# A mixture-of-experts kernel: later row loads on ScalarE and a deeper queue of weight transfers on SyncE

## Chip, cores and metric

One core of a Trainium2 chip. The metric is the device time in microseconds of one execution; the median of three runs is compared. Lower is better.

## The reference

Inputs are `x` (4 x 256 x 256, so 1024 tokens of 256 values), a context `ctx` (4 x 256 x 64) and the weights. All arithmetic is float32.

```
x = x + tanh(g_xattn) * (0.6 * sigmoid(si + sj + b) + 0.4 * layernorm(x))   # si, sj: ctx @ W
n = layernorm(x)
scores = sigmoid(n @ w_router)                       # 32 experts in 8 groups of 4
sfc = scores + corr_bias                             # best 4 groups by the sum of their top 2,
topk_idx = top 6 experts of those groups by sfc      # then the best 6 experts
routed = sum over the 6 of scores[e] * (silu(n @ gate_w[e]) * (n @ up_w[e])) @ down_w[e]   # inner size 176
shared = silu(n @ sh_gate_w) * (n @ sh_up_w) @ sh_down_w                                   # inner size 352
x = x + tanh(g_ffn) * (routed + shared)
```

1024 tokens with 6 experts each are 6144 pairs of a token and an expert.

## The kernel before

The kernel has three stages, written out engine by engine with semaphores.

**Front (0 to about 68 us).** Inputs come in on SyncE's queue (L269 to L278). The first residual, both layer norms, the router and the choice of experts run on VectorE, ScalarE and TensorE; the shared expert runs beside them. The tokens are in eight blocks of 128. GpSimd (`place`, L397) scatters every normalized row six times, once for each of its experts, into `rows_dram`, a table in HBM ordered by expert: 48 indirect transfers of 128 rows, the first 24 (blocks 0 to 3) counted by `s_scat`, the rest by `s_rest`. A table `tiles` says for each tile of 128 pairs which expert it has and at which row it begins. Full tiles that the first 24 scatters fill come first, then those that need all scatters, and last the tiles that are not full; the last two bits of an entry say what the tile's load must wait for (`s_placed`, L250). The tiles that are not full read zero rows too, which SyncE writes behind all weights (`guard`, L307).

**Expert loop (64 tiles, four rounds of 16 turns).** Each tile's rows are loaded from `rows_dram` into one of eight buffers (`xg`, four of them lie in `rows`), and then, in turn t:
- TensorE (`iteration`, L724) transposes the rows of tile t+2 (`transpose_x`, L690), multiplies tile t+1 with the gate and up weights (`gate_up`, L696), transposes the hidden values of tile t (L704), and multiplies tile t-1 with the down weights (`down`, L710).
- ScalarE (`turn`, L535) copies the transposed rows of t+2 (L511), takes silu of t+1 (L516), issues the loads that `FETCH` gives to this turn, and scales the result of t-1 into `y` (L525). `y` has 16 buffers: eight in `xnT`, then `scores`, `chosen`, `key` and `mark`, and four in `rows`.
- VectorE (`turn`, L1042) copies, gates, and takes the weight and the row numbers of tile t+1 (`take`, L1029, which counts `s_taken`).
- GpSimd (`add`, L403) sends each result to HBM by an indirect transfer that adds it to one of two sums. Even tiles go to one sum, odd tiles to the other, so each add waits for the one two before it (L409).

Who loads the tiles: ScalarE tiles 0 to 3 ahead of the loop, SyncE tiles 4 to 7, ScalarE tiles 8 to 31 inside its turns, SyncE tiles from 32 on as buffers come free. `FETCH` maps a tile to the turn in which ScalarE issues its load. A load (L244) waits for the scatters that it needs and for its buffer, and what stands behind it on ScalarE waits too.

**Weights.** The expert weights, 17 MB, stay in SBUF. They come in eight batches of four experts, each batch in three transfers of 704 KB (down, gate, up), all on SyncE's queue (`weights`, L280). `weights_there` waits for one transfer, and with the last of a batch it raises `s_ready` by four, on which TensorE waits in the first round (L737). Six batches are issued first, then SyncE waits for the table and the first 24 scatters, issues the loads of tiles 4 to 7, and goes on with batches 6 and 7, then with the zero rows.

```
            def weights(i, part):
                n = 3 * i + part
                if n >= FLOW:
                    weights_there(n - FLOW)
```

**End.** SyncE reads both sums back after the last add of each (L335 to L340), VectorE adds them to x (L1065, L1071), and the result is stored.

Of the kernel before, what the change touches and what calls it, by code (L numbers as in the profile page):

```python
# [19 lines left out]
ROUND = 16  # L20
XRING = 8
# [7 lines left out]
def gated_xattn_moe(nc, x, ctx, g_xattn, g_ffn, w_adj, b_adj, w_router, corr_bias, gate_w, up_w, down_w,  # L29
                    sh_gate_w, sh_up_w, sh_down_w, out):  # L30
    B, N, H = x.shape
    D = ctx.shape[2]
    E, _, M = gate_w.shape
    T = B * N
    J = T // P
    HALVES = N // P
    K = H // P
    I = 2
# [14 lines left out]
    REST = 16 * (J - JH) * TOPK  # L53
    BATCH = E // 8

    FETCH = {t: t - XRING + (t > XRING) for t in range(XRING, 2 * ROUND)}
    SEGS = 3

    SOON = E - BATCH

    FLOW = 3
    GUARDS = 8
    AHEAD = 6

# [6 lines left out]
    with ExitStack() as stack:  # L71
# [6 lines left out]
        def sem(name):  # L78
            return stack.enter_context(nc.semaphore(name))
# [129 lines left out]
        s_xin = [sem(f"s_xin{b}") for b in range(B)]  # L209
        s_ctx, s_wadj, s_gates, s_cb, s_wr, s_shw = (sem(n) for n in  # L210
            ("s_ctx", "s_wadj", "s_gates", "s_cb", "s_wr", "s_shw"))
        s_expw = [sem(f"s_expw{i}_{part}") for i in range(8) for part in range(3)]
        s_ready = sem("s_ready")
        s_const, s_clear = sem("s_const"), sem("s_clear")
        s_guard = [sem(f"s_guard{i}") for i in range(GUARDS)]
# [24 lines left out]
        def load_last(eng):  # L240

            return eng.value_load(last_i[0:1, 0:1], min_val=LEAST - 1, max_val=ROUNDS - 2) + 1

        def load(eng, t, s, all_placed=False):  # L244

            v = eng.value_load(tiles[1:2, bass.ds(t, 1)], min_val=0, max_val=4 * (E // 2 * PAIR - P) + SEGS - 1)
            at = v >> 2
            known = isinstance(t, int)
            if not all_placed:
                eng.wait_ge(s_placed, (v & 3) + 1)  # L250
                eng.sem_inc(s_passed, 1)
            if not known or t >= XRING:
                eng.wait_ge(s_xT, t - (XRING - 1))
                if not known:
                    eng.sem_inc(s_passed, 1)
                eng.wait_ge(s_taken, t - (XRING - 1))
                if not known:
                    eng.sem_inc(s_passed, 1)
            eng.dma_start(xg[s % XRING], rows_dram[bass.ds(at, P), :]).then_inc(s_load[s % XRING], 16)

        @block.sync
        def _(sp):
            def weights_there(n):

                sp.wait_ge(s_expw[n], 16)
                if n % 3 == 2:
                    sp.sem_inc(s_ready, BATCH)

            sp.dma_start(ctx_sb, ctx.rearrange("b (h p) d -> p (b h) d", p=P)).then_inc(s_ctx, 16)  # L269
            for b in range(B):  # L270
                sp.dma_start(xs[:, b * HALVES:(b + 1) * HALVES, :],
                             x_rows[:, b * HALVES:(b + 1) * HALVES, :]).then_inc(s_xin[b], 16)
            sp.dma_start(cb[:, :], corr_bias.partition_broadcast(P)).then_inc(s_cb, 16)
            sp.dma_start(wr[:, :, :], w_router.rearrange("(p k) e -> p k e", k=K)).then_inc(s_wr, 16)
            sp.dma_start(sgate[:, :, :], sh_gate_w.rearrange("(p k) m -> p k m", k=K)).then_inc(s_shw, 16)
            sp.dma_start(sup[:, :, :], sh_up_w.rearrange("(p k) m -> p k m", k=K)).then_inc(s_shw, 16)
            for i, c in enumerate(CHUNKS):
                sp.dma_start(sdown[0:c.stop - c.start, i, :], sh_down_w[c, :]).then_inc(s_shw, 16)  # L278

            def weights(i, part):  # L280
                n = 3 * i + part
                if n >= FLOW:
                    weights_there(n - FLOW)
                es = slice(i * BATCH, (i + 1) * BATCH)
                if part == 0:
                    sp.dma_start(wd[:, es, :, :].rearrange("p e i c -> p e (i c)"),
                                 down_w[es].rearrange("e (p i) c -> p e (i c)", i=I)).then_inc(s_expw[n], 16)
                else:
                    if i == 7 and part == 1:
                        sp.wait_ge(s_x1, J)  # L290
                        sp.wait_ge(s_shy, J)
                    sp.dma_start(wgu[:, es, part - 1, :, :].rearrange("p e k m -> p e (k m)"),
                                 (gate_w, up_w)[part - 1][es].rearrange("e (p k) m -> p e (k m)", k=K)).then_inc(s_expw[n], 16)

            for i in range(AHEAD):
                for part in range(3):
                    weights(i, part)

            sp.wait_ge(s_tiles, 1)
            sp.wait_ge(s_scat, 16 * JH * TOPK)  # L300
            for t in range(XRING // 2, XRING):
                load(sp, t, t)
            for i in range(AHEAD, 8):
                for part in range(3):
                    weights(i, part)

            def guard(i):  # L307

                es = slice(i * E // 2 // GUARDS, (i + 1) * E // 2 // GUARDS)
                if i >= 2:  # L310
                    sp.wait_ge(s_guard[i - 2], 16)
                sp.dma_start(rows_dram[0:E // 2 * PAIR, :].rearrange("(e q) c -> q e c", q=PAIR)[T:T + P, es, :],
                             zeros[:, :].unsqueeze(1).to_broadcast([P, E // 2 // GUARDS, ROW])).then_inc(s_guard[i], 16)

            sp.wait_ge(s_const, 3)
            for n in range(24 - FLOW, 24):
                weights_there(n)
            for i in range(GUARDS):
                guard(i)
            for i in range(GUARDS - 2, GUARDS):  # L320
                sp.wait_ge(s_guard[i], 16)
            sp.wait_ge(s_placed, 2)
            sp.sem_inc(s_placed, 1)

            last = load_last(sp)
            with sp.Fori(2, ROUNDS) as i:
                with sp.If(i < last + 1):
                    for s in range(ROUND):
                        load(sp, i * ROUND + s, s, all_placed=True)

            sp.wait_ge(s_gu, last * ROUND + ROUND)
            sp.sem_inc(s_passed, 1)
            for i in LEFT:
                for s in [s for s in range(ROUND) if INTO[s] == i]:
                    sp.wait_ge(s_add[s], (last + 1) * 16)  # L335
                    sp.sem_inc(s_passed, 1)
                for b in range(B):
                    js = slice(b * HALVES, (b + 1) * HALVES)
                    sp.dma_start(sums[i][:, js, :],
                                 sums_dram[i][0:T, :].rearrange("(j p) c -> p j c", p=P)[:, js, :]).then_inc(s_sums[i][b], 16)  # L340
            for b in range(B):
                sp.wait_ge(s_fin, b + 1)
                sp.dma_start(out_rows[:, b * HALVES:(b + 1) * HALVES, :],
                             xs[:, b * HALVES:(b + 1) * HALVES, :]).then_inc(s_out, 16)
            sp.wait_ge(s_out, 16 * B)

        @block.gpsimd
        def _(pool):
# [8 lines left out]
            def number(to, pattern, base, channel):  # L357

                n = math.prod(size for _, size in pattern)
                chain(pool.iota(iota_i[0:to.shape[0], 0:n], pattern=pattern, base=base, channel_multiplier=channel))  # L360
                chain(pool.tensor_copy(to, iota_i[0:to.shape[0], 0:n]))
# [76 lines left out]
        def _(act):  # L438
# [96 lines left out]
            def turn(i, s, left=ROUND, old=2, fetch=()):  # L535
                t = i * ROUND + s
                if left > 2:
                    copy_xT(t + 2, s % 2)
                if left > 1:
                    silu(t + 1, (s + 1) % 2)  # L540
                for n in fetch:
                    load(act, n, n % ROUND)
                if s:
                    scale_y(t - 1, s - 1, old > 0, i)
                elif old:
                    scale_y(t - 1, ROUND - 1, old > 1, i - 1)

            for i in range(2):
                for s in range(ROUND):
                    turn(i, s, left=2 * ROUND, old=i, fetch=[n for n in FETCH if FETCH[n] == i * ROUND + s])  # L550
            last = load_last(act)
# [549 lines left out]
```

## Time and profile before

| | us |
|---|---|
| median of 3 runs | 280.91 |
| lowest and highest run | 277.37, 281.61 |
| the profiled execution | 277.37 |
| its span | 275.5 |
| TensorE busy | 222.5 (81%) |
| GpSimd busy | 157.7 (57%) |
| VectorE busy | 123.2 (45%) |
| ScalarE busy | 86.5 (31%) |

The rows that follow are from one profiled execution. A row of the timeline is: start in us, duration in us, engine, line, operation, written tensor <- read tensors, count, and in brackets the idle time of the engine just before it and what the profile takes for its end. A name with q (ACTq, SPq) is an engine's queue of issued transfers. The row "DMA to landing" gives the shortest, median and longest time from issue to landing of the transfers in a window. PEclk is the granted clock of TensorE as a share of full speed.

### The profile page before, as it was taken

The page shows a single profiled execution, that of the slowest core. Times are in us where ns is not written, and L with a number is a line of the kernel's source. Part 1 is how long each engine was busy: PE and PEld are TensorE (multiplying, and loading weights), DVE is VectorE, ACT ScalarE, POOL GpSimd, SP SyncE. Part 2 cuts the span into 40 slices and gives each one's busy share as a digit, 9 for nine tenths or more (in the row PEclk, how much of TensorE's full clock was granted, in tenths as well). Part 3 has the DMA queues.
Part 4 walks back from the last instruction along what each step waited for, and adds up shares of the span by engine and source line. Part 5 has one row for each costly group of instructions (what it writes and reads, how often), then busy time and mean ns, then how long its engine had stood idle before and what let it go on. Part 6 is the DMA issues. An engine that isn't in the chain of part 4 may idle for free.

```text
span 275.5 us, 5126 instructions
## 1 busy us (share of the span) xinstructions
PE 222.5 (81%) x1055; PEld 174.3 (63%) x1056; DVE 123.2 (45%) x517; ACT 86.5 (31%) x237; POOL 157.7 (57%) x145
## 2 busy tenths in 40 slices
PE   7929989977079999999999999999999999920000
PEld 6918778855047777777777777777777777710000
DVE  3578988895003344334444444444344434400025
ACT  3234421110023444443444344434444444310000
POOL 6024677777777342644556656666655666766600
PEclk9775999997658999999999999999999999985555
DMA  5999999999999999999777677775666655555587
GB/s 156 257 237 211 399 312 296 299 324 351 289 390 315 321 231 252 202 200 258 123 106 158 98 125 116 117 117 98 120 122 108 103 97 58 57 57 57 53 216 265
DMA packets 41854, 52.84 MB, mean 192 GB/s; under 512 B 5576, under 2 KB 36648, under 8 KB 41832
## 3 DMA queue, kind: packets, MB, share of 16 engines
q1 hardware_dynamic: 25080, 30.59, 38.5%
q0 software_dynamic: 12128, 17.86, 36.0%
q10 hardware_dynamic: 4624, 4.15, 5.8%
q8 instruction: 8, 0.13, 0.2%
q14 instruction: 14, 0.11, 0.2%
HBM read 31.31 MB, written 21.27 MB: 191 GB/s over the span
## 4 chain that ended last, share of the span: by engine, by line
PE 70%; DMA 15%; DVE 5%; issue 3%; POOL 2%; ACT 2%; ACTq 2%; SPq 1%; POOLq 0%
PE pG L696 29%; PE pY L710 20%; PE pG L634 6%; PE pX L690 5%; PE pH L704 5%; DMA sum_dram<-rows,idx 3%; DMA xg<-rows_dram 3%; DMA badj<-in_L_xattn_b_dram 2%; DMA rows_dram<-rows,row_i 2%; PE pH L600 2%; DMA wgu<-sum_dram 2%; PE pY L645 2%; POOL rows_dram L400 1%; DMA sum_dram<-chosen,idx 1%; DMA sum_dram<-xnT,idx 1%
## 5 line engine op out<-in xcount | busy, mean ns | idle before, releaser
L696 PE MATMUL pG<-wgu,sdown 128*128 x256 | 89.2, 472 | 1.1 <-ACT sdown L511 0.7
L412 POOL DMA_INDIRECT sum_dram<-xnT,idx x32 | 49.6, 1551 | 39.7 <-DMA sum_dram<-xnT,idx 17.9
L710 PE MATMUL pY<-wd,sup 88*128 x256 | 66.0, 380 | 0.1
L400 POOL DMA_INDIRECT rows_dram<-rows,row_i x48 | 47.1, 981 | 19.9 <-issue 13.8
L1027 DVE COPY sup<-pH 88x256 f32<-88x256 f32 x64 | 26.9, 421 | 67.6 <-PE pH L704 67.6
L696 PEld LDWEIGHTS pG<-wgu,sdown 128*128 128x128 f32 x256 | 45.0, 196 | 15.9 <-issue 2.7
L710 PEld LDWEIGHTS pY<-wd,sup 88*128 88x128 f32 x256 | 43.5, 190 | 3.9 <-issue 0.5
L412 POOL DMA_INDIRECT sum_dram<-rows,idx x16 | 24.8, 1547 | 13.7 <-issue 4.2
L516 ACT ACTIVATE sgate<-pG 128x176 f32<-128x176 f32 x64 | 20.3, 317 | 35.0 <-PE pG L696 34.7
L704 PEld LDWEIGHTS pH<-ident,sgate 128*88 128x88 f32 x128 | 20.6, 162 | 15.8 <-issue 0.6
L511 ACT ACTIVATE sdown<-pX 128x256 f32<-128x256 f32 x64 | 24.1, 376 | 19.1 <-PE pX L690 18.4
L525 ACT ACTIVATE xnT<-pY,wt 128x256 f32<-128x256 f32 x32 | 15.1, 473 | 30.8 <-PE pY L710 13.1
L704 PE MATMUL pH<-ident,sgate 128*88 128x128 f32 x128 | 24.8, 276 | 0.0
L1023 DVE TENSOR_TENSOR sgate<-sgate,pG 128x176 f32<-128x176 f32 x64 | 20.7, 323 | 5.7 <-ACT sgate L516 5.6
L690 PE MATMUL pX<-ident,xg 128*128 128x128 f32 x64 | 13.5, 294 | 8.6 <-DMA xg<-rows_dram 8.6
L690 PEld LDWEIGHTS pX<-ident,xg 128*128 128x128 f32 x64 | 12.5, 198 | 11.4 <-issue 9.0
L1065 DVE TENSOR_TENSOR xs<-xs,wgu 128x512 f32<-128x512 f32 x4 | 2.7, 692 | 25.5 <-DMA wgu<-sum_dram 25.5
L634 PE MATMUL pG<-xnT,sgate 128*128 128x256 f32 (+1 forms) x48 | 13.8, 414 | 0.3 <-DVE wgu L925 0.3
L1033 DVE COPY wt<-xg 128x1 f32 x32 | 4.9, 154 | 19.7 <-issue 12.2
L690 PEld LDWEIGHTS pX<-ident,rows 128*128 128x128 f32 x64 | 12.5, 195 | 1.5
L645 PE MATMUL pY<-sdown,wgu 128*128 128x256 f32 (+1 forms) x48 | 12.8, 423 | 0.6 <-DVE wgu L925 0.6
L634 PE MATMUL pG<-xnT,sup 128*128 128x256 f32 (+1 forms) x48 | 13.2, 400 | 0.0
(166 smaller groups left out, 240.4 us busy)
## 6 DMA issues: line engine op xcount, KB each, us to landing
wd<-in_L_ffn_down_w_dram SPq DMA_DIRECT2D x8, 704.0 KB
wgu<-in_L_ffn_gate_w_dram SPq DMA_DIRECT2D x8, 704.0 KB, 12.8
wgu<-in_L_ffn_up_w_dram SPq DMA_DIRECT2D x8, 704.0 KB, 11.8
rows<-rows_dram SPq DMA_DIRECT2D x20, 144.5 KB, 2.3
xg<-rows_dram ACTq DMA_DIRECT2D x16, 144.5 KB, 5.8
rows_dram<-zeros SPq DMA_DIRECT2D x8, 289.0 KB, 5.2
xg<-rows_dram SPq DMA_DIRECT2D x16, 144.5 KB, 2.4
sum_dram<-zeros POOLq DMA_DIRECT2D x2, 1152.0 KB, 13.4
```

Source lines behind the costliest of these rows:

```text
L400: pool.indirect_dma_start(rows_dram[:, :], bass.IndirectOffsetOnAxis(ap=row_i[:, j, k:k + 1], axis=0), rows[:, j, :], None).then_inc(done, 16)
L412: pool.indirect_dma_start(sums_dram[INTO[s]][:, :], bass.IndirectOffsetOnAxis(ap=idx[:, s:s + 1], axis=0), y[s], None, compute_op=ALU.add) ...
L511: nc.scalar.activation(xT[:, par, :, :].rearrange("p k t -> p (k t)"), pX[par][:, 0:K * P], ACT.Copy).then_inc(s_xTc, 1)
L516: nc.scalar.activation(sg[:, par, :], pG[par][:, 0:M], ACT.Silu).then_inc(s_silu, 1)
L634: ins = nc.tensor.matmul(pG[u % 2][0:m, i * GROUP * P:(i + 1) * GROUP * P], w[:, k, c], xnT[:, k, b * GROUP * P:(b + 1) * GROUP * P], star ...
L645: ins = nc.tensor.matmul(pY[j % 2][:, 0:H], sh[0:m, b % 2, i, (j % GROUP) * P:(j % GROUP + 1) * P], sdown[0:m, i, :], start=(i == 0), stop ...
L690: ins = nc.tensor.transpose(pX[par][:, k * P:(k + 1) * P], xg[s][:, 0:H].rearrange("t (p k) -> t k p", k=K)[:, k, :], ident[:, :])
L696: ins = nc.tensor.matmul(pG[par][:, 0:2 * M].rearrange("t (g m) -> t g m", g=2), xT[:, par, k, :], wgu[:, bass.ds(e, 1), :, k, :].rearrang ...
L704: ins = nc.tensor.transpose(pH[par][0:MI, i * P:(i + 1) * P], h[:, par, :].rearrange("t (p i) -> t i p", i=I)[:, i, :], ident[:, :])
L710: ins = nc.tensor.matmul(pY[par][:, 0:H], hT[0:MI, par, i, :], wd[:, bass.ds(e, 1), i, :], start=(i == 0), stop=(i == I - 1))
L1023: V.tensor_tensor(h[:, par, :], sg[:, par, :], pG[par][:, M:2 * M], ALU.mult).then_inc(s_h, 1)
L1027: V.tensor_copy(hT[0:MI, par, :, :].rearrange("p i t -> p (i t)"), pH[par][0:MI, 0:I * P]).then_inc(s_hTc, 1)
```

## The change

`FETCH` puts the loads of tiles 9 to 31 into later turns: tile t in turn t-4 up to tile 16 (before: t-7), then between t-5 and t-6. The weights get one semaphore per batch instead of one per transfer, and SyncE waits by batches: it issues batch i and then waits for batch i-2, where before each transfer waited for the one three before it.

```diff
-    FETCH = {t: t - XRING + (t > XRING) for t in range(XRING, 2 * ROUND)}
+    CLOSE, WIDE = 4, 6
+    FETCH = {XRING: 0} | {t: t - CLOSE for t in range(XRING + 1, ROUND + 1)}
+    FETCH |= {t: max(t - WIDE, ROUND - CLOSE + (t - ROUND) // 2) for t in range(ROUND + 1, 2 * ROUND)}
...
-    FLOW = 3
+    LAG = 2
...
-        s_expw = [sem(f"s_expw{i}_{part}") for i in range(8) for part in range(3)]
+        s_expw = [sem(f"s_expw{i}") for i in range(8)]
...
-            def weights_there(n):
-
-                sp.wait_ge(s_expw[n], 16)
-                if n % 3 == 2:
-                    sp.sem_inc(s_ready, BATCH)
+            def weights_there(i):
+                sp.wait_ge(s_expw[i], 48)
+                sp.sem_inc(s_ready, BATCH)
...
             def weights(i, part):
-                n = 3 * i + part
-                if n >= FLOW:
-                    weights_there(n - FLOW)
...
             for i in range(AHEAD):
                 for part in range(3):
                     weights(i, part)
+                if i >= LAG:
+                    weights_there(i - LAG)
+            for i in range(AHEAD - LAG, 4):
+                weights_there(i)
 
             sp.wait_ge(s_tiles, 1)
             sp.wait_ge(s_scat, 16 * JH * TOPK)
             for t in range(XRING // 2, XRING):
                 load(sp, t, t)
             for i in range(AHEAD, 8):
-                for part in range(3):
+                weights(i, 0)
+                if i - LAG >= 4:
+                    weights_there(i - LAG)
+                for part in (1, 2):
                     weights(i, part)
...
             sp.wait_ge(s_const, 3)
-            for n in range(24 - FLOW, 24):
-                weights_there(n)
+            for i in range(8 - LAG, 8):
+                weights_there(i)
```

Each transfer of batch i then raises `s_expw[i]` instead of `s_expw[n]`.

## Rows read from the trace of the kernel before

**Rows 1.** The page: busy time of each engine over the whole span.
```profile
PE 222.5 (81%) x1055; PEld 174.3 (63%) x1056; DVE 123.2 (45%) x517; ACT 86.5 (31%) x237; POOL 157.7 (57%) x145
```

**Rows 2.** The chain of waits: start us, us, what; two pieces near the end.
```profile
241.67 0.48 ACT rows L525
242.25 3.82 DMA sum_dram<-xnT,idx
```

**Rows 3.** The timeline of GpSimd (POOL): last scatter, then adds 0, 12, 60, 63.
```profile
91.39 0.96 POOL L400 DMA_INDIRECT rows_dram<-rows,row_i  x1 [0.30 <-issue]
98.43 1.61 POOL L412 DMA_INDIRECT sum_dram<-xnT,idx  x1 [6.07 <-ACT xnT L525]
...
136.95 1.55 POOL L412 DMA_INDIRECT sum_dram<-rows,idx  x1 [0.30 <-ACT xnT L525]
...
254.06 1.55 POOL L412 DMA_INDIRECT sum_dram<-rows,idx  x1 [0.87 <-issue]
...
260.78 1.55 POOL L412 DMA_INDIRECT sum_dram<-rows,idx  x1 [0.47 <-issue]
```

**Rows 4.** The timeline of ScalarE (ACT): the load of turn 5, the result of tile 60.
```profile
97.51 0.34 ACTq L259 DMA_DIRECT2D rows<-rows_dram  x1
...
238.19 0.47 ACT L525 ACTIVATE rows<-pY,wt 128x256 f32<-128x256 f32 x1 [0.77 <-PE pY L710]
```

**Rows 5.** The timeline of TensorE (PE): two gate_ups, then the begin of turn 7.
```profile
82.01 2.55 PE L696 MATMUL pG<-wgu,sdown 128*128 x4
...
97.63 1.35 PE L696 MATMUL pG<-wgu,sdown 128*128 x4
...
99.90 0.39 PE L690 MATMUL pX<-ident,xg 128*128 128x128 f32 x2
```

**Rows 6.** Line L259 on ScalarE, loads issued 94.7-100.5, 104.7-113, 114.7-123 us.
```profile
DMA to landing us min/median/max: 7.7/7.8/8.5
...
DMA to landing us min/median/max: 5.2/5.2/5.2
...
DMA to landing us min/median/max: 3.3/3.4/3.9
```

**Rows 7.** Line L412, adds issued 97-102, 107-113, 113-124, 134-240 us.
```profile
DMA to landing us min/median/max: 8.8/8.9/9.1
...
DMA to landing us min/median/max: 4.5/4.6/4.7
...
DMA to landing us min/median/max: 4.4/5.1/5.4
...
DMA to landing us min/median/max: 3.6/3.9/4.9
```

**Rows 8.** Line L400, the 26 scatters issued from 59.5 to 91.4 us.
```profile
DMA to landing us min/median/max: 5.8/6.3/7.4
```

**Rows 9.** The timeline of SyncE's queue (SPq): weights, loads, last weights, zero rows.
```profile
72.76 0.37 SPq L292 DMA_DIRECT2D wgu<-in_L_ffn_up_w_dram  x1
74.51 4.54 SPq L259 DMA_DIRECT2D rows<-rows_dram  x4
...
100.91 0.37 SPq L292 DMA_DIRECT2D wgu<-in_L_ffn_up_w_dram  x1
112.65 16.07 SPq L312 DMA_DIRECT2D rows_dram<-zeros  x8
```

**Rows 10.** Windows: busy us (instructions) per engine, PEclk, DMA share, GB/s.
```profile
18.00:24.00 6.00, 4.72 (x17) 3.99 (x18) 4.78 (x17) 2.93 (x8) 2.96 (x3) 0.50 0.76 211
...
94.00:98.00 4.00, 4.00 (x22) 3.25 (x21) 2.00 (x8) 1.43 (x5) 0.00 (x0) 1.00 0.85 252
98.00:112.00 14.00, 14.00 (x69) 10.84 (x68) 5.29 (x21) 6.34 (x18) 6.29 (x4) 1.00 0.99 239
...
134.00:240.00 106.00, 106.00 (x510) 82.54 (x509) 46.09 (x172) 45.47 (x128) 66.93 (x44) 1.00 0.67 107
```

**Rows 11.** Windows: the first turns of the loop; columns as in rows 10.
```profile
78.00:84.00 6.00, 5.28 (x12) 3.04 (x11) 0.34 (x1) 1.08 (x3) 4.48 (x6) 0.50 1.05 384
```

More of the change, by code:

```diff
@@ L286, in weights @@
                     sp.dma_start(wd[:, es, :, :].rearrange("p e i c -> p e (i c)"),
-                                 down_w[es].rearrange("e (p i) c -> p e (i c)", i=I)).then_inc(s_expw[n], 16)
+                                 down_w[es].rearrange("e (p i) c -> p e (i c)", i=I)).then_inc(s_expw[i], 16)
                 else:
@@ L292, in weights @@
                     sp.dma_start(wgu[:, es, part - 1, :, :].rearrange("p e k m -> p e (k m)"),
-                                 (gate_w, up_w)[part - 1][es].rearrange("e (p k) m -> p e (k m)", k=K)).then_inc(s_expw[n], 16)
+                                 (gate_w, up_w)[part - 1][es].rearrange("e (p k) m -> p e (k m)", k=K)).then_inc(s_expw[i], 16)
             for i in range(AHEAD):
```

## The prediction

> **What bounds the kernel now.** I read four things in this order: the busy times, the end of the chain of waits, the timeline of GpSimd (POOL), and the landing times of the transfers. TensorE (PE) is busy 81% of the span [rows 1], and from 134 to 240 us it is busy for 106.00 of 106.00 us [rows 10], so it looks like the bound. The chain of waits agrees: it goes from the scaling of a result on ScalarE (L525) at 241.67 to an accumulating transfer of GpSimd at 242.25 [rows 2]. But look at the names. ScalarE wrote `rows` there, which is the result of tile 62; the transfer at 242.25 sends an `xnT` buffer, which is tile 55 (`y` has 16 buffers, and `xnT` are the first eight). The profile named the wrong releaser: result 55 had been there for long.
>
> The accumulating transfers (adds, L412) are the real bound. Each waits for the one two before it. Add 0 is issued at 98.43, add 12 at 136.95, add 63 at 260.78 [rows 3]. The result of tile 60 is ready at 238.19 + 0.47 = 238.66 [rows 4], and its add is issued at 254.06 [rows 3]: it lies ready for 15.4 us. So the adds form one chain from 98.43 on, and TensorE runs about 15 us ahead of them, six tiles. What shortens or lengthens that chain is read in two parts:
> - From add 12 to add 63 it takes 123.8 us, 2.43 a tile (half of a landing of 3.9 plus about 0.9 around it [rows 7]). The loop of TensorE takes 2.5 a tile, so its lead hardly changes.
> - From add 0 to add 12 it takes 38.5 us, where 12 x 2.43 would be 29.2. These 9.3 us are contention: adds 0 and 1 land after 8.8 to 9.1 us, beside weights that are still coming, later ones after 4.4 to 5.4 [rows 7], beside the zero rows that SyncE (SP) writes from 112.65 on [rows 9].
>
> Its start, 98.43, is set by GpSimd too: 48 scatters at 1.27 us each, the last issued at 91.39, and its landing (5.8 to 7.4 us, median 6.3 [rows 8]).
>
> **Edit 1, FETCH.** No load is added or removed; 23 of the 24 loads that ScalarE issues inside its turns come later (tile 8 stays in turn 0). Tile t goes from turn t-7 to turn t-4 for tiles 9 to 16, then to turns between t-5 and t-6. TensorE needs tile t at the start of its turn t-2. ScalarE's load of turn 5 goes out at 97.51 [rows 4], TensorE's turn 7 starts at 99.90 [rows 5]: the new cover is 2.4 us. Loads issued from 95 to 100 land after 7.7 to 8.5 us, at 105 after 5.2, from 115 on after 3.3 to 3.9 [rows 6]. So turn 7 waits for tile 9 until about 106.0: 6.1 us. ScalarE's turn 7 cannot go on before TensorE's, so tile 11 is issued only 2.6 us into turn 7 (97.51 is 2.6 after the start of turn 5, 99.90 - 5.0 = 94.9). Two turns thus take 2.6 + landing where they took 5.0: tiles 11, 13 and 15 cost 2.6 + 5.2 - 5.0 = 2.8, then 1.5, then 1.0. Tile 17 and later have three turns of cover and more and cost nothing. Sum: 6.1 + 2.8 + 1.5 + 1.0 = 11.4 us.
>
> The clock adds to it. After the idle stretch before the loop the granted clock is 0.50 (1.2 GHz of 2.4), for 78 to 84 us [rows 11], and a gate_up that takes 1.35 us takes 2.55 there [rows 5]. If the 6 us gap brings that back, two turns take about 4.9 instead of 2.5, partly beside landings that are waited for anyway: 1 to 5 us, I take 1. TensorE falls 12.4 us behind, between 11 and 20.
>
> This costs no time as long as it stays below the 15.4 us by which TensorE leads the adds. That cover is thin. On the other side it frees the transfer engines: seven loads of 144.5 KB move from before 134 us to after it, and so do not run beside the first adds. The first 13 adds lose 9.3 us in a stretch of 35; seven loads fewer end that stretch some 4 us earlier (1.0 MB at the 239 to 252 GB/s that the engines moved from 94 to 112 us [rows 10]). 4/35 x 9.3 = 1.1, between 0 and 3. I take -1.
>
> ScalarE's other work is queued behind each load: in a turn the scaling of the last result follows it. A load also waits for `s_placed`, and a later load waits less. Both have the 15 us of cover.
>
> **Edit 2, the weights.** The same 24 transfers of 704 KB. Before, at most three are in flight; after, SyncE issues three batches (nine transfers) before it waits for the first, and keeps six to nine in flight. The increments of `s_ready` are the same, one per batch; that of batch 4 comes behind four loads instead of ahead of them, at about 74 us, where the loop has not begun. SyncE's own loads of tiles 4 to 7 go out at 74.51 now, since SyncE stands before them at the weights (72.76) [rows 9]; they will go out with `s_scat`, some 6 us earlier, but behind the same eighteen weight transfers in SyncE's queue, so they land when they did.
>
> What it gains: the transfer engines are nearly full while weights come (0.99 from 98 to 112 us), except at 18 to 24 (0.76) and 94 to 98 (0.85) [rows 10]. A deeper queue can fill 6 x 0.24 + 4 x 0.15 = 2 us. Weights, and behind them the zero rows, then end about 2 us earlier than 112.65 and about 134: 2/35 x 9.3 = 0.5, between 0 and 2. I take -0.5.
>
> What it costs: at 92 to 101 us there are four to five weight transfers in flight where there were three. The trace of before shows no depth over three. It does show less: with three in flight an add lands after 8.9, with one or two (108 to 110 us) after 4.6 [rows 7], and the loads fell alike, from 7.8 to 5.2 [rows 6]. If landing grows with depth, 4.3 us for one and a half transfers, the last scatter lands 2 to 3 us later and adds 0 and 1 another 1 to 3 later: up to +5. If it does not, 0. It counts once, at the start of the chain, since the queue has drained by 112. I take +1.5, nearer to the lower end because only four and not nine remain at 98 us.
>
> The Trainium skill bears on this ("DMA: Bandwidth & Descriptors", "Queues, rings and completion order"): each transfer engine takes turns between the queues that have work, packet by packet. By that rule depth alone delays nobody, and the term would be 0; by the rows it is up to +5, and the fall from 8.9 to 4.6 speaks for the rows.
>
> **Sum.** -1 - 0.5 + 1.5 = 0, on the profiled execution's 277.37 us (span 275.5 and 1.9 around it). That execution is the fastest of the three; the median is 280.91. I give 280.5, next to the median.
>
> **Rivals.**
> - TensorE becomes the bound (slower). Loads 0 to 3 meet five weight transfers instead of three and land some 4 us later, the stalls are 12 instead of 11, and the low clock costs 5: 21 us against a lead of 15.4. It decides from 15.4 on, one for one: 5.6, and with +0.5 of the other terms about 287. For it: landings that follow depth, and the thin cover. Against it: the sum of my own terms is 12.4, and low clock and waiting overlap. The same page of the Trainium skill, in "Rules for kernel authors", says to issue a transfer early and wait for it late; edit 1 does the opposite.
> - Contention goes (faster). Without three ScalarE loads beside them adds 0 and 1 land in 5 to 6 us, -3.5; the zero rows end earlier and take -3: about 274. For it: 9.3 us are there to win. Against it: weights alone keep the engines full until about 110.
> - The queue does not get deeper. SyncE's issues take 0.37 us with three in flight [rows 9]; with more, they might block. Then edit 2 does nothing and edit 1 is hidden: 280.
>
> **How the numbers follow.** Forecast (all hidden) 0.55; TensorE bound 0.20; contention goes 0.15; queue not deeper 0.10. A change of 2% is about what a measurement of this kernel can tell from none. Faster 0.15, within 2% 0.55 + 0.10 = 0.65, slower 0.20. The range reaches from the faster case, 274.5, to a little beyond the slower one, 288.
>
> **What would show it.** Right: TensorE has a wait of about 6 us on `xg<-rows_dram` near 100 us and two or three smaller ones up to 127; its loop ends near 254 instead of 242; add 0 is at 98 to 101 and add 63 within 3 us of 260.8, with the results waiting only some 3 us for their adds. Edit 2 right: weights all issued by 86 us, zero rows start near 110. Wrong: adds that start directly behind L525 (TensorE has become the bound), adds 0 and 1 over 11 us (depth counts fully), or add 12 before 133 (contention was the load's).

## The result and the profile after

The change makes the kernel slower: 288.73 us median of four runs (287.89 to 289.43) against 280.99 before, ratio 1.031 with a 95% interval of 1.023 to 1.040. The profiled execution took 288.16 us, its span is 286.3; the one of the kernel before took 277.37, the fastest of its four. I had forecast 280.5 us and no measurable change, in a range up to 288.0; the time lies outside it. The executions of one kernel fall into a faster and a slower group, so below a median is over all executions of a run, a ratio over the faster ones alone, and the column "traced" gives the time of the one execution from which a run's rows come.

The page of the changed kernel, busy times and the shares of the chain of waits:

```profile
PE 234.0 (82%) x1055; PEld 179.9 (63%) x1056; DVE 123.4 (43%) x517; ACT 86.7 (30%) x237; POOL 157.6 (55%) x145
...
PE 51%; SPq 28%; DMA 14%; issue 3%; ACT 1%; ACTq 1%; DVE 0%; POOLq 0%
```

TensorE does the same work (1055 instructions, as in [rows 1]) and is busy 11.5 us longer; its mean granted clock is 0.878, where it was 0.890. SyncE's queue (SPq) has 28% of the chain, where it had 1%. The timeline of SyncE's queue shows why (start, duration, line; the lines have moved by a few against the kernel before):

```profile
13.29 4.21 SPq L289 DMA_DIRECT2D wgu<-in_L_ffn_gate_w_dram  x1
...
23.11 13.15 SPq L289 DMA_DIRECT2D wgu<-in_L_ffn_gate_w_dram  x1
...
61.76 9.31 SPq L283 DMA_DIRECT2D wd<-in_L_ffn_down_w_dram  x1
...
74.83 3.82 SPq L289 DMA_DIRECT2D wgu<-in_L_ffn_up_w_dram  x1
80.08 6.96 SPq L261 DMA_DIRECT2D rows<-rows_dram  x4
...
117.34 13.40 SPq L316 DMA_DIRECT2D rows_dram<-zeros  x8
```

Issuing one weight transfer took 0.37 us before [rows 9]. Now one issue lasts 3.8, 9.3, even 13.15 us. SyncE does not wait for a semaphore there, it stands inside the issue. The first issue of over 4 us is that of the fifth weight transfer, at 13.29. Four were on their way then, if the first lands as it did before, where SyncE's wait for it ended at 19.49. The loads of tiles 4 to 7 stand behind the weights in program order and go out at 80.08, where they went out at 74.51 [rows 9]; the first of the four takes 2.7 us to issue itself, and lands 15.1 us after its issue began (TensorE starts on it at 95.23), where it took 10.8. The zero rows start at 117.34, not earlier than the 112.65 of before.

The timeline of TensorE: transposes of tile 4 and of tile 9 with the wait in front of them, and the gate_up after each:

```profile
95.23 0.70 PE L694 MATMUL pX<-ident,rows 128*128 128x128 f32 x2 [5.46 <-DMA rows<-rows_dram]
96.17 2.71 PE L700 MATMUL pG<-wgu,sdown 128*128 x4 [0.24 <-issue]
...
114.64 0.70 PE L694 MATMUL pX<-ident,xg 128*128 128x128 f32 x2 [3.86 <-DMA xg<-rows_dram]
115.60 2.71 PE L700 MATMUL pG<-wgu,sdown 128*128 x4 [0.25 <-issue]
...
127.39 0.51 PE L694 MATMUL pX<-ident,rows 128*128 128x128 f32 x2 [0.45 <-DMA rows<-rows_dram]
...
132.39 0.51 PE L694 MATMUL pX<-ident,rows 128*128 128x128 f32 x2 [1.50 <-DMA rows<-rows_dram]
```

There are two delays, not one. Turn 2 now starts at 95.23. In the kernel before it started at 87.42, without a wait:

```profile
87.42 0.39 PE L690 MATMUL pX<-ident,rows 128*128 128x128 f32 x2
```

Turn 7 starts at 114.64 instead of 99.90 [rows 5]. Behind each of these two gaps the clock is low: a gate_up takes 2.71 us, about as in the first turns of before [rows 5, 11].

The adds, from the timeline of GpSimd (adds 0, 2, 11, 12, 60, 63), and the results of tiles 11 and 60 from that of ScalarE:

```profile
101.64 1.61 POOL L416 DMA_INDIRECT sum_dram<-xnT,idx  x1 [6.53 <-ACT xnT L529]
...
111.15 1.55 POOL L416 DMA_INDIRECT sum_dram<-xnT,idx  x1 [6.01 <-DMA sum_dram<-xnT,idx]
...
143.33 1.55 POOL L416 DMA_INDIRECT sum_dram<-mark,idx  x1 [3.22 <-ACT mark L529]
146.22 1.55 POOL L416 DMA_INDIRECT sum_dram<-rows,idx  x1 [1.35 <-issue]
...
265.61 1.55 POOL L416 DMA_INDIRECT sum_dram<-rows,idx  x1 [1.19 <-issue]
...
272.15 1.55 POOL L416 DMA_INDIRECT sum_dram<-rows,idx  x1 [0.49 <-issue]
```

```profile
142.09 0.47 ACT L529 ACTIVATE mark<-pY,wt 128x256 f32<-128x256 f32 x1 [2.64 <-issue]
...
263.78 0.47 ACT L529 ACTIVATE rows<-pY,wt 128x256 f32<-128x256 f32 x1 [0.77 <-PE pY L714]
```

This time the names agree: `mark` is written until 142.56 and sent at 143.33. The result of tile 60 is ready at 264.25 and sent at 265.61, 1.4 us later, where it lay 15.4 us before [rows 3, 4]. TensorE has become the bound. Add 63 is 11.4 us later (272.15 against 260.78): its result comes 25.3 us later (268.67 against 243.38), and the time that it lies shrinks from 17.4 to 3.5 us. The two traced executions differ by 10.8 us, the medians by 7.7.

Add 0 is 3.2 us later, too, but that is no part of the sum: from add 6 on each add follows its result within 0.8 to 3.5 us, so the start of the chain no longer counts. Part of it comes from the front, where the first scatter was issued 1.6 us later in this execution. `e10_after_act` below, with the same batched weights, has add 0 at 98.67; `e2_weights_only` has it at 99.92 and `e7_close6` at 101.47. Whether the change adds to it stays open.

### The profile page after: what moved, and what is told of

It is laid out like the page before. It is cut to its first block, busy times and chain, and to the rows that moved or that the text cites. A ratio compares the mean times of both kernels' runs of the same rounds, so it can differ in the third digit from the quotient of the medians.

```text
span 286.3 us, 5125 instructions
## 1 busy us (share of the span) xinstructions
PE 234.0 (82%) x1055; PEld 179.9 (63%) x1056; DVE 123.4 (43%) x517; ACT 86.7 (30%) x237; POOL 157.6 (55%) x145
## 4 chain that ended last, share of the span: by engine, by line
PE 51%; SPq 28%; DMA 14%; issue 3%; ACT 1%; ACTq 1%; DVE 0%; POOLq 0%
PE pG L700 25%; PE pY L714 17%; SPq L289 16%; SPq L283 8%; DMA rows<-rows_dram 7%; PE pX L694 5%; PE pH L708 4%; DMA xg<-rows_dram 3%; DMA sum_dram<-rows,idx 3%; DMA wgu<-sum_dram 2%; SPq L278 1%; SPq L343 1%; SPq L271 1%; DVE xs L1075 0%; ACT sgate L520 0%
## 5 line engine op out<-in xcount | busy, mean ns | idle before, releaser
L700 PE MATMUL pG<-wgu,sdown 128*128 x256 | 92.5, 486 | 3.6 <-ACT sdown L515 2.1
L714 PE MATMUL pY<-wd,sup 88*128 x256 | 68.2, 390 | 0.0
L700 PEld LDWEIGHTS pG<-wgu,sdown 128*128 128x128 f32 x256 | 46.4, 202 | 20.3 <-issue 7.7
L714 PEld LDWEIGHTS pY<-wd,sup 88*128 88x128 f32 x256 | 45.1, 197 | 4.1 <-issue 0.2
L708 PEld LDWEIGHTS pH<-ident,sgate 128*88 128x88 f32 x128 | 20.7, 162 | 16.8 <-issue 2.2
L708 PE MATMUL pH<-ident,sgate 128*88 128x128 f32 x128 | 25.3, 280 | 0.0
L529 ACT ACTIVATE xnT<-pY,wt 128x256 f32<-128x256 f32 x32 | 15.1, 473 | 30.3 <-PE pY L714 17.8
L694 PE MATMUL pX<-ident,rows 128*128 128x128 f32 x64 | 13.2, 289 | 7.4 <-DMA rows<-rows_dram 7.4
L694 PEld LDWEIGHTS pX<-ident,rows 128*128 128x128 f32 x64 | 12.4, 198 | 10.3 <-DMA rows<-rows_dram 8.6
L638 PE MATMUL pG<-xnT,sgate 128*128 128x256 f32 (+1 forms) x48 | 14.7, 434 | 0.0
## 6 DMA issues: line engine op xcount, KB each, us to landing
rows<-rows_dram SPq DMA_DIRECT2D x20, 144.5 KB, 2.3
xg<-rows_dram ACTq DMA_DIRECT2D x16, 144.5 KB, 4.7
xg<-rows_dram SPq DMA_DIRECT2D x16, 144.5 KB, 2.8
```

Source lines behind the costliest of these rows:

```text
L638: ins = nc.tensor.matmul(pG[u % 2][0:m, i * GROUP * P:(i + 1) * GROUP * P], w[:, k, c], xnT[:, k, b * GROUP * P:(b + 1) * GROUP * P], star ...
L694: ins = nc.tensor.transpose(pX[par][:, k * P:(k + 1) * P], xg[s][:, 0:H].rearrange("t (p k) -> t k p", k=K)[:, k, :], ident[:, :])
L700: ins = nc.tensor.matmul(pG[par][:, 0:2 * M].rearrange("t (g m) -> t g m", g=2), xT[:, par, k, :], wgu[:, bass.ds(e, 1), :, k, :].rearrang ...
L708: ins = nc.tensor.transpose(pH[par][0:MI, i * P:(i + 1) * P], h[:, par, :].rearrange("t (p i) -> t i p", i=I)[:, i, :], ident[:, :])
L714: ins = nc.tensor.matmul(pY[par][:, 0:H], hT[0:MI, par, i, :], wd[:, bass.ds(e, 1), i, :], start=(i == 0), stop=(i == I - 1))
```

## The experiments

The same measures run through all of them: when the result of tile 63 is ready (start plus duration of the 64th scaling on ScalarE), how long the result of tile 60 lies before its add, when add 63 starts, and the time. Each ratio is against the kernel before, run beside it on the same chip.

```
kernel                 result 63   vs before   60 lies   add 63    traced    median    ratio (95%)
before                 243.38      0           15.4      260.78    277.37    280.99
changed                268.67      +25.3       1.4       272.15    288.16    288.73    1.031 (1.023-1.040)
e1_fetch_only          262.41      +19.0       1.6       265.99    281.83    280.17    1.004 (1.000-1.009)
e2_weights_only        253.29      +9.9        10.4      265.86    282.22    280.81    1.000 (0.994-1.006)
e3_five_ahead          265.64      +22.3       2.7       270.43    286.82    285.01    1.018 (1.007-1.029)
e7_close6              256.65      +13.3       9.0       267.69    284.19    280.80    0.991 (0.982-0.999)
e8_before_five         244.42      +1.0        16.3      262.65    279.18    280.97    0.999 (0.992-1.006)
e10_after_act          257.90      +14.5       2.0       262.00    278.27    278.88    0.999 (0.993-1.006)
three sums:
e4_three_sums          255.34                  1.3       258.77    276.80    271.36    0.961 (0.948-0.973)
e5_three_sums_fetch    262.83                  1.4       266.14    284.74    285.75    1.017 (1.009-1.026)
e6_three_sums_five     248.11                  1.4       251.44    269.13    273.67    0.963 (0.953-0.972)
e9_three_sums_act      242.94                  1.3       246.15    264.49    265.91    0.953 (0.942-0.965)
```

The theory (A): the adds are the bound, TensorE leads them by 15 to 18 us, each edit alone fits into that lead, both together do not. Rivals: FETCH alone is the price (B), or the deeper queue slows scatters and adds (C).

**e1_fetch_only.** The kernel before with the new FETCH.

```diff
-    FETCH = {t: t - XRING + (t > XRING) for t in range(XRING, 2 * ROUND)}
+    CLOSE, WIDE = 4, 6
+    FETCH = {XRING: 0} | {t: t - CLOSE for t in range(XRING + 1, ROUND + 1)}
+    FETCH |= {t: max(t - WIDE, ROUND - CLOSE + (t - ROUND) // 2) for t in range(ROUND + 1, 2 * ROUND)}
```

> Only the later loads (FETCH), weights as before. Theory A (two delays of TensorE add up, about 10 us from tiles 4 to 7 and about 15 from FETCH, against the 15 to 18 us by which its results lead the adds): FETCH alone fits into the lead, so the time stays within 2 us of before, 281 to 283, with TensorE's loop ending 12 to 17 us later and the results 0 to 5 us ahead of their adds. Theory B (FETCH alone is the price): 287 to 289.

280.17 us, ratio 1.004, just under the 281 expected and within 2 us of before: B falls. TensorE waits for tile 9 as forecast, and in this execution for tile 4 a little:

```profile
90.63 0.50 PE L692 MATMUL pX<-ident,rows 128*128 128x128 f32 x2 [1.63 <-DMA rows<-rows_dram]
...
110.56 0.70 PE L692 MATMUL pX<-ident,xg 128*128 128x128 f32 x2 [4.80 <-DMA xg<-rows_dram]
```

Its results come 19.0 us later and the lead is used up in this execution: the adds follow the results, and add 63 is 5.2 us later. FETCH alone sits at the edge. Result 1 was 5.4 us late already (96.29 against 90.94), so 13.7 are FETCH's.

**e2_weights_only.** The changed kernel with the old FETCH.

```diff
-    CLOSE, WIDE = 4, 6
-    FETCH = {XRING: 0} | {t: t - CLOSE for t in range(XRING + 1, ROUND + 1)}
-    FETCH |= {t: max(t - WIDE, ROUND - CLOSE + (t - ROUND) // 2) for t in range(ROUND + 1, 2 * ROUND)}
+    FETCH = {t: t - XRING + (t > XRING) for t in range(XRING, 2 * ROUND)}
```

> Only the batched weights, FETCH as before. Theory A: SyncE's queue blocks in front of the loads of tiles 4 to 7 again, TensorE waits about 5 us for tile 4 and ends 8 to 11 us later, hidden by the lead: 281 to 284. Theory C (the deeper queue slows the scatters, the start of the adds and the first adds, and that is the price): 286 to 289, add 0 at 101 us or later, first adds landing after more than 9 us.

280.81 us, ratio 1.000: C falls as the price. SyncE's loads go out at 80.53, and TensorE waits for tile 4. From the timelines of SyncE's queue and of TensorE:

```profile
80.53 6.34 SPq L259 DMA_DIRECT2D rows<-rows_dram  x4
```

```profile
96.10 0.70 PE L692 MATMUL pX<-ident,rows 128*128 128x128 f32 x2 [9.26 <-DMA rows<-rows_dram]
```

That makes the last result 9.9 us late, and the lead hides it: result 60 still lies for 10.4 us. Add 0 is at 99.92 and the first adds land after 9.0 to 9.8 us, somewhat more than the 8.8 to 9.1 of [rows 7]. In this execution (282.22 us, above its median) add 63 is 5.1 us later although its result was there, so the chain of adds itself was slower; in e7_close6 (284.19) it was 6.9. The medians and ratios of both runs show no such price.

The load of tile 4 shows a second cost of the deeper queue. Here it took 15.5 us from issue to landing:

```profile
DMA to landing us min/median/max: 15.5/15.5/15.5
```

With the weights as before, e1_fetch_only issued its loads at nearly the same time:

```profile
80.82 4.47 SPq L261 DMA_DIRECT2D rows<-rows_dram  x4
```

There TensorE had tile 4 at 90.63, at most 9.8 us after the issue. In the kernel before the load took 10.8 us, in e4_three_sums 9.8; with batched weights it took 15.1 (changed), 15.5 (here) and 16.0 (e7_close6).

**e3_five_ahead.** The changed kernel with `AHEAD = 5`.

```diff
-    AHEAD = 6
+    AHEAD = 5
```

> The changed kernel with AHEAD = 5 instead of 6: SyncE issues one weight batch less before the loads of tiles 4 to 7, so that it is not blocked when the first 24 scatters have landed. Theory A: those loads go out near 70 us, the 5 us wait of TensorE on tile 4 goes, its delay falls by 7 to 9 us, and the time falls to 281 to 284. Theories B and C: no change, 287 to 289.

285.01 us, between the two answers, so neither was met. The loads go out at 70.35 and the wait for tile 4 is gone, as theory A has it. But TensorE's delay fell only from 25.3 to 22.3 us: the loads of tiles 9 and 11 are waited for longer, against 3.86 and none in the changed kernel:

```profile
103.43 0.70 PE L694 MATMUL pX<-ident,xg 128*128 128x128 f32 x2 [5.28 <-DMA xg<-rows_dram]
...
115.29 0.50 PE L694 MATMUL pX<-ident,xg 128*128 128x128 f32 x2 [3.07 <-DMA xg<-rows_dram]
```

TensorE reaches these turns earlier, while weights still come. The edit moved a batch of weights too, so it was no clean test; e10_after_act repeats it without that.

**e10_after_act.** The changed kernel; ScalarE issues tiles 4 to 7 behind tiles 0 to 3, and SyncE only weights.

```diff
-            for t in range(XRING // 2, XRING):
-                load(sp, t, t)
...
-            for t in range(XRING // 2):
+            for t in range(XRING):
                 load(act, t, t)
```

> The changed kernel with the loads of tiles 4 to 7 issued by ScalarE instead of by SyncE, everything else as changed. Theory A (SyncE, blocked in issuing weights, is why tile 4 comes late, and the two delays add up): TensorE's wait for tile 4 goes, the delay falls from 25 to about 17 us, and the time is 280 to 283. e3_five_ahead, which was meant to show this, gave 285 since its weights came later; if the batched weights cost in another way too (weights or zero rows later), this kernel also stays at 284 to 288.

278.88 us, just under the 280 expected, ratio 0.999: the whole price of the change is gone, with FETCH and the batched weights both in place. On ScalarE's queue the four loads go out from 74.59 on, with no weights ahead of them. For two of them, tiles 6 and 7, the trace has the time to landing:

```profile
74.59 4.24 ACTq L261 DMA_DIRECT2D rows<-rows_dram  x4
...
DMA to landing us min/median/max: 7.9/8.0/8.1
```

TensorE has no wait for tile 4, still 5.86 us for tile 9, and ends 14.5 us later, which the lead just covers. The begins of turns 7 and 8:

```profile
106.16 0.70 PE L692 MATMUL pX<-ident,xg 128*128 128x128 f32 x2 [5.86 <-DMA xg<-rows_dram]
...
111.78 0.60 PE L692 MATMUL pX<-ident,xg 128*128 128x128 f32 x2
```

The Trainium skill ("DMA: Bandwidth & Descriptors", "Issuing engines are not separate DMA queues") says that issuing from several engines saves only the sequencer's time for the issue, usually small beside the transfer. Here the issues of weights ahead of the loads lasted up to 9.3 us each on SyncE from 55 us on, and the other queue saved more than that time, since the landing fell, too. The load of tile 6 took 10.9 us from issue to landing on SyncE's queue in the changed kernel and takes 7.9 on ScalarE's; that of tile 4 took 15.1 to 16.0 with batched weights, and 7.8 on ScalarE's queue in e9_three_sums_act.

**e7_close6.** The changed kernel with four turns of cover for tiles 9 to 16.

```diff
-    CLOSE, WIDE = 4, 6
+    CLOSE, WIDE = 6, 6
```

> The changed kernel with CLOSE = 6 instead of 4, so that the loads of tiles 9 to 16 have four turns of cover (about 7.4 us) instead of two (2.4), weights in batches as in the change. Theory A (both delays of TensorE are needed to use up its lead): the delay falls from 25 to 10 to 13 us, is hidden again, and the time is 280 to 283. If the cause were the batched weights together with any later load: 286 to 289.

280.80 us, ratio 0.991. TensorE waits 9.58 us for tile 4, longer than in the changed kernel, and only 0.41 us for one later tile. The delay is 13.3 us and hidden. So taking away either delay brings the time back.

**e8_before_five.** The kernel before with `AHEAD = 5` (the diff of e3_five_ahead).

> The kernel before with AHEAD = 5 instead of 6: the same edit as in e6_three_sums_five, with two sums. Theory A: TensorE's results only lead by more, the adds are the bound, and the time stays within 2 us of before (278 to 282). If TensorE's early turns count here too: 270 to 275.

280.97 us, ratio 0.999. The loads go out at 69.15 instead of 74.51, and the time does not follow. TensorE now waits 3.18 us for weights (`s_ready`, raised at L267), which the lead hides:

```profile
102.80 1.45 PE L696 MATMUL pG<-wgu,sdown 128*128 x4 [3.18 <-SPq L267]
```

**e4_three_sums.** The kernel before with a third sum in HBM, which attacks the chain of adds directly.

```diff
-SUMS = 2
+SUMS = 3
...
-    INTO = [0, 1] * (ROUND // SUMS)
+    INTO = [0, 1, 2] * 4 + [0, 1, 2, 1]
```

> The kernel before with three sums in HBM instead of two, so that an add mostly waits for the one three before it; one more sum of 1 MB is cleared, read back and added. If the chain of adds is the bound, adds follow one another in 1.9 to 2.2 us until they have caught up with TensorE, the last one starts at 245 to 248 instead of 261, and the end costs 5 to 7 us more: 270 to 276. If TensorE is the bound: 284 to 288, since only the extra sum is left.

271.36 us, ratio 0.961, although one sum more is cleared, read back and added. That shows that the adds, not TensorE at 81%, bounded the kernel before. The last add starts at 258.77, not at 245 to 248, since TensorE waited in this execution for tile 4, too:

```profile
96.15 0.70 PE L690 MATMUL pX<-ident,rows 128*128 128x128 f32 x2 [8.45 <-DMA rows<-rows_dram]
```

SyncE's loads went out at 86.33 here, with the old weights. So a late tile 4 is not the batched weights' alone. With the old weights and SyncE's loads behind six batches the loads went out at 74.5, 77.8, 80.8 and 86.3 in four traces (before, e5, e1, e4), and TensorE waited 0, 0, 1.6 and 8.5 us. With batched weights they went out at 80.1, 80.5 and 81.1, and it waited 5.5, 9.3 and 9.6: at the same issue time it waits longer.

**e5_three_sums_fetch.** e4_three_sums with the new FETCH (the diff of e1_fetch_only).

> The three-sum kernel of e4_three_sums (271.4 us) with the new FETCH added. There the adds follow TensorE within 1 to 3 us, so nothing hides what FETCH costs TensorE. Theory A (FETCH delays TensorE by 12 to 17 us, which two sums hid): 282 to 288. If the delay is hidden by something else than the chain of adds: 271 to 274.

285.75 us against 271.36, and 1.017 against 0.961 as ratios: what cost 1 us with two sums costs 14 to 16 us where TensorE is the bound. The adds follow ScalarE at once; from the timelines of GpSimd and ScalarE:

```profile
249.21 1.55 POOL L414 DMA_INDIRECT sum_dram<-scores,idx  x1 [0.95 <-ACT scores L527]
```

```profile
247.96 0.47 ACT L527 ACTIVATE scores<-pY,wt 128x256 f32<-128x256 f32 x1 [0.77 <-PE pY L712]
```

**e6_three_sums_five.** e4_three_sums with `AHEAD = 5`.

> The three-sum kernel with AHEAD = 5, so that SyncE issues the loads of tiles 4 to 7 one weight batch earlier (86.3 us in e4_three_sums, where TensorE then had tile 1's result only at 102). Theory A: TensorE is the bound there and gains 8 to 12 us at turn 2: 260 to 265. If the start of the loop is not what counts: 270 to 273.

A miss: 273.67 us, ratio 0.963 against 0.961, no gain. The loads go out at 69.14, and the wait for tile 4 is gone, but the weights that they overtook are now late. TensorE waits for `s_ready`, raised at L267:

```profile
105.63 2.71 PE L696 MATMUL pG<-wgu,sdown 128*128 x4 [5.87 <-SPq L267]
```

**e9_three_sums_act.** e4_three_sums with tiles 4 to 7 on ScalarE (the diff of e10_after_act).

> The three-sum kernel with the loads of tiles 4 to 7 issued by ScalarE behind those of tiles 0 to 3, where no weights stand in front of them, instead of by SyncE. Theory A: they go out at 73 to 79 us and land 8 us later, TensorE's wait of 8.5 us for tile 4 goes, weights keep their order, and since TensorE is the bound with three sums the time falls to 262 to 267. If something else holds the loop there: 270 to 274.

265.91 us, ratio 0.953 (0.942 to 0.965), faster than both kernels. Neither tile 4 nor weights are waited for: result 63 is ready at 242.94, as early as in the kernel before, and its add starts at 246.15 instead of 260.78.

## Why the prediction was wrong

- **The bound of before: right.** Two adds apart, 15.4 us of lead, the wrong releaser in the chain. A third sum took 4% off, and FETCH cost 1 us with two sums and 14 to 16 with three.
- **Edit 1, the cost: right in kind, small in size.** I had 12.4 us (11 to 20). FETCH's share was 13.7 in e1_fetch_only and 14.5 in e10_after_act, in the changed kernel 14.9 (25.3 less the 10.4 by which result 1 was late), and 16.8 in e5_three_sums_fetch, counted in the same way. The term that was too small is the clock, for which I took 1 us. In e10_after_act turn 7 begins 6.3 us late (I had 6.1), turn 8 is 3.1 us further behind (111.78, where the kernel before has 102.40) at a granted clock of 0.50 from 106 to 112 us, and the turns after it add 5.1 (I had 5.3). FETCH alone nearly fills the lead of 15.4, as "that cover is thin" said.
- **Edit 2, the step that failed:** "they will go out with `s_scat`, some 6 us earlier [...] so they land when they did". They went out 5.6 us later, since SyncE stood in the issues ahead of them, and the load of tile 4 landed after 15.1 us instead of 10.8. The second part is what the batched weights bring in every trace of them with six batches ahead; the late issue alone is not: with the old weights the loads went out at 80.82 in e1_fetch_only, and TensorE waited only 1.6 us. Here it waited 5.46 us, the clock fell with it (0.50 from 95 to 100 us), and result 1 came 10.4 us late, 2.2 of which were there at result 0, ahead of this wait. I had this term at zero, and it is what carries the sum over the lead: 10.4 + 14.9 = 25.3 us against 15.4, an excess of 9.9. With the 1.4 us for which result 60 still lies this is 11.3, about the 11.4 by which add 63 is later.
- **Edit 2, "keeps six to nine in flight": not so.** From the fifth weight transfer on most issues lasted 1.6 to 13.15 us, and the last weights were issued at 99.12, not by 86. The rival "the queue does not get deeper" had the blocking, but took it for harmless. I had looked for what the blocked issue does to the weights, and not for what stands behind it on SyncE.
- **Depth, +1.5 us: not seen in the changed kernel.** Adds 0 and 1 landed after 8.4 to 8.7 us, against 8.8 to 9.1 [rows 7]; in e2_weights_only they took 9.0 to 9.8 and in e7_close6 9.6 to 10.0, but in e1_fetch_only, with the old weights, 9.3 to 9.4.
- **Less contention, -1 and -0.5 us: not seen.** The zero rows started at 117.3, 122.7, 120.0 and 124.7 in the four traces with batched weights and SyncE's loads, later than 112.65. e10_after_act has them at 110.42, so batched weights alone do not delay them, and e4_three_sums, with the old weights, has them at 122.97.
- **The rival "TensorE becomes the bound" came true** at about its price (287; measured 288.7), with a chance of 0.20. Its mechanism was half right: the second delay came from tiles 4 to 7, not mainly from tiles 0 to 3, and TensorE fell 25.3 us behind instead of 21. That the price agrees is partly luck.

What stays open: how many transfers SyncE's queue holds before an issue blocks. Also why tile 4 is late in some executions with the old weights: SyncE's loads went out up to 12 us apart, and no run separated that. And whether batched weights slow the adds themselves, as the traced executions of e2_weights_only and e7_close6 suggest and their medians do not.

## What to carry to other kernels

Name the buffer at both ends of a wait before you believe the chain: a result that was written 15 us ago is no releaser, and an engine busy 81% of the span may only be running ahead of the bound. A lead like that hides one delay and is spent by the next, so add up all delays of a change against the same lead, at their upper ends. A load issued behind bulk transfers on one queue waited for them twice here, once in the sequencer and once in the queue, and on another queue it did neither: urgent small loads belong there.

## What the runs showed of the hardware

- In the kernel before, where a transfer waits for the one three before it, an issue of a 704 KB transfer on SyncE's queue took 0.32 to 0.49 us from 19.49 on. Where the queue was let run deeper, single issues took 3.8, 9.3 and 13.15 us.
- The load of tile 4 (144.5 KB) on SyncE's queue, behind such a deeper run of weights, landed 15.1 to 16.0 us after its issue began (three traces), against 9.8 to 10.8 behind at most three weight transfers (before, e1, e4) and 7.8 on ScalarE's queue (e9).
- After TensorE had waited for tile 9 (until 114.64) and for tile 4 (until 95.23), one gate_up each took 2.71 us instead of 1.35, at the lower of the two clock levels. The granted clock was 0.50 from 95 to 100 us, and 0.51 from 114 to 120:

```profile
114.00:120.00 6.00, 5.11 (x12) 3.30 (x13) 0.66 (x2) 0.70 (x2) 2.10 (x2) 0.51 0.63 157
```
